# Expert numbers read behind down-projections and states, and tiles moved by four places

## The chip, the cores and the metric

One core of a Trainium2 chip. The metric is the device time of one execution in microseconds; the median of three runs of the kernel before is 497.48 us (497.19 to 498.09). Engines: TensorE (PE) with a queue for matmuls and one for weight loads, VectorE (DVE), ScalarE (ACT), GpSimd (POOL), SyncE (SP), which issues transfers. Each engine has a sequencer that goes through its instructions in order: waits on semaphores, register arithmetic and loads of a register from memory (TENSOR_LOAD) are executed by the sequencer itself.

## The reference

Input x is (32, 256, 128) in float32: 8192 tokens of 128 numbers. Cut to what matters:

```python
xn = layernorm(x)
# attention, 16 heads, keys of 4, values of 8
q, k, v = xn @ Wq, xn @ Wk * 4 ** -0.5, xn @ Wv
log_gate = log_sigmoid(xn @ Wg1 @ Wg2) / 16
gate = silu(xn @ Wg + bg)
state = state * exp(log_gate) + k[:, None] * v[None, :]      # token by token, per sequence and head
o = q @ state
s = (gate * (o - mean(o)) * rsqrt(var(o) + eps)) @ Wo        # mean and var per head
# mixture of 8 experts, the best two of each token
logits = xn @ router_w.T
vals, idx = top_k(logits, 2); weights = softmax(vals)
y = sum over the two of weights * (gelu(xn @ w1[e]) @ w2[e])
out = x + s * silu(y)
```

## The kernel before

The tokens are 64 tiles of 128, in 16 blocks of four tiles (two sequences each). The work has three stretches.

First (to about 95 us) all blocks are normalised, transposed and routed. Each token belongs to one of 28 pairs of experts; GpSimd scatters the normalised rows with 64 indirect transfers into a table in memory (`slots`), sorted by pair. Since each pair's rows are padded to whole tiles, 91 tiles (SLOTS) of 128 rows come out of it. For each tile two numbers tell where its experts' weights begin (`expert_at`, one partition of SBUF).

Then come the steps k = 1 to 14 (FAR), each with eight places e = 0 to 7; each engine has its own function that walks over steps and places in a fixed order, and semaphores tie them together. In step k the attention of block k-1 is finished, the projections of block k+1 and the decays of block k are made: `past_sums` in place 1, `states` in places 1 to 4, `cross` in 3, `turn_go` in 2, `project` in 1, 2, 4 and 5, `decay` in 5, `out_proj` in 7. Beside that, each place takes one tile through the experts. `units(step, e, ahead)` tells which tile stands `ahead` places later (or earlier, if negative); tile 0 stands in step 3, place 0, and tile 90 in step 14, place 2. For tile u TensorE does:

- three places before it, for every second tile: `turn_slots` (L1208) transposes two tiles into `turn_ps`; `keep_slots` on VectorE (L945) splits them into a high and a low half, `slot_t`
- one place before it: `read_experts` (L1217) loads its two expert numbers into registers of the sequencer (two `value_load`). In places 0, 6 and 7 it stands ahead of the down-projection, in 2 to 5 behind it, in 1 behind the states
- in its place: `up` (L1221), 12 matmuls into `h_ps[u % 2]`, with addresses worked out from the registers; it waits for the gelu of tile u-2, which reads the same bank
- two places later: `down` (L1234), into `y_ps[u % 2]`

ScalarE does `gelu` in the tile's place, `weigh_first` two places later, the tanh of a pair (`silu_tanh`) three places behind its second tile; VectorE `add_second` and `silu_of`, GpSimd `send_back`, an indirect transfer into `mixed`. SP loads the tiles from `slots` in order, 14 ahead (RING), the first after all 64 scatters have landed.

In place 6 ScalarE changes its function table for the exponentials and logarithms of the decays and of the head norms, and changes it back ahead of the gelu of place 7.

The output gate of a block is made in three steps: `add_bias` adds bg to the projection (VectorE for blocks 0 to 2; GpSimd for block k+1 in place 7 of step k, and in place 6 of step 14), `gate_tanh` (ScalarE, place 2 of step k for block k) and `gate_silu`, the product (VectorE, place 3). `gate_out` uses it in place 7 of the following step.

After step 14 the last two blocks are finished, `mixed` is loaded back, multiplied with the attention and added to x.

Of the kernel before, what the change touches and what calls it, by code (L numbers as in the profile page):

```python
# [41 lines left out]
FIRST_STEP = 3  # L42
LENT = 2
UNITS = 8
# [6 lines left out]
def gla_moe_kernel(nc, x, Wq, Wk, Wg1, Wg2, Wv, Wg, bg, Wo, router_w, w1, w2, out):  # L51
# [9 lines left out]
    with ExitStack() as ctx:  # L61
# [136 lines left out]
        STATE_SLOTS = (1, 2, 3, 4)  # L198
        PAIRS_OF_SLOTS = (SLOTS + 1) // 2
        CONSTS = 44  # L200

# [4 lines left out]
        def units(step, e, ahead):  # L206

            at = 8 * (step - FIRST_STEP) + e + ahead
            u = UNITS * (at // 8) + at % 8
            return u if at % 8 < UNITS and 0 <= u < SLOTS else None  # L210
# [21 lines left out]
        LAST_UNIT_STEP = FIRST_STEP + (SLOTS + UNITS - 1) // UNITS - 1  # L232
# [112 lines left out]
        def _(pool):  # L345
# [91 lines left out]
            def send_back(u):  # L437
                wait(pool, silu_done, u // 2 + 1)
                pool.indirect_dma_start(mixed[:, :], bass.IndirectOffsetOnAxis(slot[u % RING][:, TOKEN:TOKEN + 1].bitcast(U32), 0),  # L439
                                        silu[u // 2 % SILU][:, u % 2, :], None).then_inc(mixed_out[u % RING], 16)  # L440

            pool.wait_ge(w_small, 16 * 9)
            for k in range(FAR + 1):
                for e in range(8):
                    u = units(k, e, -5)
                    if u is not None:
                        send_back(u)
                    if LENT <= k - 1 < blocks and e < 2:
                        outer(pool, k - 1, 2 + e)
                    if LENT <= k - 1 < FAR - 1 and e == 7:  # L450
                        gate_out(pool, k - 1)
                    if k == FAR and e == 6:
                        add_bias(pool, k + 1)
                    if LENT <= k < blocks and e == 6:
                        key_decay(pool, k)
                        query_decay(pool, k)
                        outer(pool, k, 0)
                    if LENT <= k < blocks and e == 7:
                        outer(pool, k, 1)
                    if LENT <= k < FAR and e == 7:  # L460
                        add_bias(pool, k + 1)
# [20 lines left out]
        def _(act):  # L482
# [102 lines left out]
            def step(k):  # L585
                for e in range(8):
# [22 lines left out]
                    if 1 <= k and e == 2:  # L609
                        gate_tanh(k)  # L610
                    if e in PROJ_SLOTS:
                        copy_proj(k + 1, PROJ_SLOTS.index(e))
                    if e == 6:
                        if k == FAR:
                            gate_tanh(k + 1)
                            act.preload_act_table_set("natural_log_exp_and_others")
                        exponentials(k - 1 if k >= 1 else None, k, k + 1)
                        if k < FAR:
                            act.preload_act_table_set("gelu_and_others")
# [66 lines left out]
        def _(dve):  # L686
# [336 lines left out]
            for k in range(FAR + 1):  # L1023
                for e in range(8):
                    u = units(k, e, 3)
                    if u is not None and u % 2 == 0:
                        keep_slots(u // 2)
# [5 lines left out]
                    if 1 <= k < FAR and e == 6:  # L1033
                        negative_abs(k + 1)
                    if k == FAR and e == 5:
                        negative_abs(k + 1)
                    if 1 <= k and e == 5:
                        head_var(k - 1)
# [14 lines left out]
                    if 1 <= k <= LENT and e == 0:  # L1053
                        add_bias(dve, k)
                    if 1 <= k and e == 3:
                        gate_silu(k)
                    if lent(k) and e == 6:
                        key_decay(dve, k)
                        query_decay(dve, k)
                        outer(dve, k, 0)  # L1060
                    if lent(k) and e == 7:
                        outer(dve, k, 1)
                    if k == 0 and e == 7:
                        add_bias(dve, 0)
# [33 lines left out]
        def _(pe):  # L1098
# [169 lines left out]
            def step(k):  # L1268
                for e in range(8):
                    if k == FIRST_STEP - 1 and e == 5:  # L1270
                        pe.wait_ge(table_done, 1)
                        pe.wait_ge(w1_split, 2)
                        pe.wait_ge(w2_loaded, 16 * FH)
                    u = units(k, e, 3)
                    if u is not None and u % 2 == 0 and e != 1:
                        turn_slots(u // 2)
                    if units(k, e, 0) is not None:
                        up(units(k, e, 0))
                    u = units(k, 1, 3)
                    if u is not None and u % 2 == 0 and e == 0:  # L1280

                        turn_slots(u // 2)
                    if 2 <= k and e == 7:
                        out_proj(k - 2, misc_ps[1])
                    if units(k, e, 1) is not None and e in (0, 6, 7):
                        read_experts(units(k, e, 1))
                    if units(k, e, -2) is not None:
                        down(units(k, e, -2))
                    if units(k, e, 1) is not None and e in (2, 3, 4, 5):
                        read_experts(units(k, e, 1))  # L1290
# [7 lines left out]
                    if units(k, e, 1) is not None and e == 1:  # L1298
                        read_experts(units(k, e, 1))
# [4 lines left out]
                    if e == 5:  # L1304
                        decay(k)

# [74 lines left out]
```

## Time and profile before

| | |
|---|---|
| median of the runs | 497.48 us |
| the profiled execution | 496.19 us, its span 494.3 us |
| PE busy | 364.4 us (74%) |
| DVE busy | 350.1 us (71%) |
| POOL busy | 306.1 us (62%) |
| ACT busy | 277.3 us (56%) |
| chain that ended last | PE 53%, DVE 15%, issue 14%, POOL 8%, ACT 7% |
| largest group on PE | y_ps L1239, the down-projections, 102.7 us busy, 20.6 us idle ahead of them |
| TENSOR_LOADs of expert numbers (L1218) | 182, two for each tile |

The span runs from the first to the last instruction; 1.9 us of the time lie around it. "Busy" of an engine doesn't count what its sequencer does by itself. An idle time is put down to the semaphore that came last among those waited for.

### The profile page before, as it was taken

To read this page: it belongs to the slowest core of one execution; us is meant where nothing else is said; L and a number is where in the kernel's file an instruction comes from. 1 tells how busy PE (TensorE), PEld (TensorE's weight loads), DVE (VectorE), ACT (ScalarE), POOL (GpSimd) and SP (SyncE) were. 2 spreads that over 40 slices of the span, in tenths; PEclk is the share of its full clock that TensorE was granted. 3 is DMA by queue.
4 is the path that set the end of the run, shared out by engine and by line. 5 is a ranking of instruction groups with operands and counts; after the bars stand their busy time and mean duration, and the time that the engine had idled before them with its cause. 6 is when DMAs were issued, how large, how long until landed. Compare 5 with 4: busy or idle time off the path is not lost.

```text
span 494.3 us, 11449 instructions
## 1 busy us (share of the span) xinstructions
PE 364.4 (74%) x2909; PEld 272.8 (55%) x2909; DVE 350.1 (71%) x807; ACT 277.3 (56%) x608; POOL 306.1 (62%) x340
## 2 busy tenths in 40 slices
PE   0534245565789898989898989899898989875542
PEld 0423122222458676777777776777776767753222
DVE  7986878587676767768584858575767677474995
ACT  1565164424467656675758485747666665744342
POOL 5618877777062838475656648384838474667971
PEclk9999999586999999999999999999999999995875
DMA  5976111233210110212111111111011211011847
GB/s 148 262 210 111 44 44 55 83 114 113 54 33 23 29 50 28 56 31 56 31 53 34 52 33 50 39 41 51 28 56 29 56 28 33 18 34 56 294 124 216
DMA packets 49931, 35.82 MB, mean 72 GB/s; under 512 B 6681, under 2 KB 45345, under 8 KB 49873
## 3 DMA queue, kind: packets, MB, share of 16 engines
q1 hardware_dynamic: 44912, 24.83, 18.4%
q0 software_dynamic: 4960, 10.27, 6.7%
q8 instruction: 30, 0.49, 0.4%
q14 instruction: 29, 0.23, 0.2%
HBM read 16.93 MB, written 18.14 MB: 71 GB/s over the span
## 4 chain that ended last, share of the span: by engine, by line
PE 53%; DVE 15%; issue 14%; POOL 8%; ACT 7%; SPq 1%; DMA 1%; DVEq 0%; POOLq 0%; ACTq 0%
PE y_ps L1239 15%; PE state_ps L1169 10%; PE h_ps L1229 4%; POOL slots L419 3%; PE h_ps L1231 3%; PE h_ps L1230 3%; DVE qs L899 2%; PE misc_ps L1205 2%; PE misc_ps L1107 2%; ACT row L487 2%; PE misc_ps L1265 2%; PE misc_ps L1109 1%; PE misc_ps L1108 1%; PE turn_ps L1212 1%; PE misc_ps L1178 1%
## 5 line engine op out<-in xcount | busy, mean ns | idle before, releaser
L439 POOL DMA_INDIRECT mixed<-silu,slot x91 | 91.9, 1010 | 101.5 <-DVE silu L969 88.5
L1239 PE MATMUL y_ps<-w_sb,h_act 128*128 x728 | 102.7, 284 | 20.6 <-ACT h_act L566 9.5
L1239 PEld LDWEIGHTS y_ps<-w_sb,h_act 128*128 128x128 f32 x728 | 88.4, 191 | 28.0 <-issue 27.5
L959 DVE SCALAR_TENSOR_TENSOR mix<-y_ps,slot,ya 128x128 f32<-128x128 f32 x91 | 31.8, 349 | 76.0 <-ACT ya L571 75.8
L419 POOL DMA_INDIRECT slots<-row,place_u x64 | 64.5, 1007 | 30.8 <-issue 19.0
L1169 PE MATMUL state_ps<-kv,tri 128*128 128x512 f32 x120 | 68.2, 652 | 13.3 <-DVE qs L899 11.6
L566 ACT ACTIVATE h_act<-h_ps 128x512 f32<-128x512 f32 x91 | 54.4, 598 | 31.9 <-PE h_ps L1231 30.2
L506 ACT ACTIVATE proj<-misc_ps 128x448 f32<-128x448 f32 x64 | 34.5, 540 | 58.7 <-PE misc_ps L1109 58.7
L1229 PE MATMUL h_ps<-slot_t,w_hi 128*128 128x128 f16 x364 | 66.0, 219 | 1.5 <-issue 1.0
L1230 PE MATMUL h_ps<-slot_t,w_hi 128*128 128x128 f16 x364 | 65.9, 219 | 0.0
L1231 PE MATMUL h_ps<-slot_t,w_lo 128*128 128x128 f16 x364 | 65.9, 219 | 0.0
L302 POOL TENSOR_TENSOR kv<-k_dec,proj 128x512 f32<-128x512 f32 x56 | 61.5, 1103 | 1.3 <-PE h_ps L1169 0.7
L899 DVE TENSOR_TENSOR qs<-state_ps,q_dec 128x512 f32<-128x512 f32 x58 | 39.7, 684 | 18.3 <-PE state_ps L1169 12.8
L571 ACT ACTIVATE ya<-y_ps,slot 128x128 f32<-128x128 f32 x91 | 33.4, 367 | 28.9 <-PE y_ps L1239 28.7
L907 DVE TENSOR_REDUCE o<-qs 128x128 f32<-128x512 f32 x60 | 41.2, 686 | 2.0
L487 ACT ACTIVATE row<-xs,shift,rstd 128x128 f32<-128x128 f32 x56 | 22.6, 481 | 33.6 <-DVE shift L734 33.6
L1229 PEld LDWEIGHTS h_ps<-slot_t,w_hi 128*128 x364 | 36.5, 100 | 5.8 <-issue 4.5
L1230 PEld LDWEIGHTS h_ps<-slot_t,w_hi 128*128 x364 | 35.6, 98 | 5.4 <-issue 3.6
L969 DVE SCALAR_TENSOR_TENSOR silu<-mix_t,mix 128x256 f32<-128x256 f32 (+1 forms) x46 | 38.3, 832 | 0.0
L1231 PEld LDWEIGHTS h_ps<-slot_t,w_lo 128*128 x364 | 35.6, 98 | 0.0
L1169 PEld LDWEIGHTS state_ps<-kv,tri 128*128 128x128 f32 x120 | 21.1, 207 | 21.8 <-issue 20.8
L309 POOL TENSOR_TENSOR k_dec<-proj,e_neg 128x256 f32<-128x256 f32 x14 | 10.1, 722 | 33.7 <-ACT span_dec L515 22.0
(269 smaller groups left out, 801.8 us busy)
## 6 DMA issues: line engine op xcount, KB each, us to landing
slot<-slots SPq DMA_DIRECT2D x91, 65.5 KB, 1.8
xs<-in_L_attn_inputs_dram SPq DMA_DIRECT2D x32, 128.0 KB, 2.7
out_dram<-xs SPq DMA_DIRECT2D x32, 128.0 KB, 2.0
slots<-pad SPq DMA_DIRECT2D x55, 65.5 KB
back<-mixed SPq DMA_DIRECT2D x7, 256.0 KB, 2.9
mixed<-silu,slot POOLq DMA_INDIRECT x91, 2.3
w_raw<-in_L_ffn_w_dram SPq DMA_DIRECT2D x1, 1024.0 KB, 7.4
w_sb<-in_L_ffn_w_dram SPq DMA_DIRECT2D x2, 512.0 KB, 9.1
```

Source lines behind the costliest of these rows:

```text
L302: eng.tensor_tensor(kv[i][:, :].rearrange("p (h v k) -> p h v k", h=HEADS, v=DV), kk, vv, ALU.mult).then_inc(kv_done, 1)
L419: pool.indirect_dma_start(slots[:, :], bass.IndirectOffsetOnAxis(place_u[:, t:t + 1], 0), row[:, t, :], None).then_inc(sent[t // TILES], 16)
L439: pool.indirect_dma_start(mixed[:, :], bass.IndirectOffsetOnAxis(slot[u % RING][:, TOKEN:TOKEN + 1].bitcast(U32), 0), silu[u // 2 % SILU][ ...
L566: act.activation(h_act[u % 3][:, :], h_ps[u % 2][:, :], ACT.Gelu).then_inc(gelu_done, 1)
L899: dve.tensor_tensor(qs[i % 2][:, :].rearrange("p (h v k) -> p h v k", h=HEADS, v=DV), bank[:, :].rearrange("p (h v k) -> p h v k", h=HEADS ...
L907: dve.tensor_reduce(o_of(b)[:, i, :].rearrange("p (h v) -> p h v", h=HEADS), qs[i % 2][:, :].rearrange("p (h v k) -> p h v k", h=HEADS, v= ...
L969: dve.scalar_tensor_tensor(out=silu[v % SILU][:, 0:n, :], in0=mix_t[v % 2][:, 0:n, :], scalar=1.0, in1=mix[v % 2][:, 0:n, :], op0=ALU.add, ...
L1169: pe.matmul(bank[:, :], tri[:, :], kv[i][:, :], start=True, stop=True).then_inc(state_done, 1)
L1229: pe.matmul(dst, w1_hi[f][:, w], xh, start=True, stop=False)
L1230: pe.matmul(dst, w1_hi[f][:, w], xl, start=False, stop=False)
L1231: m = pe.matmul(dst, w1_lo[f][:, w], xh, start=False, stop=True)
L1239: m = pe.matmul(y_ps[u % 2][:, i * P:(i + 1) * P], h_act[u % 3][:, (2 * i + f) * P:(2 * i + f + 1) * P], w2_sb[f][:, bass.ds(experts[u][i] ...
```

## The change

- Tile 0 stands in step 2, place 4, four places sooner. `turn_slots(0)` opens that place, `up(0)` and `turn_slots(1)` close it; the wait for the tables goes from place 5 to place 1 of step 2.
- Four places hold no tile: place 7 of steps 4, 7, 10 and 13. Tile 90 stands where it stood. Behind each free place the pairs change from odd to even places or back.
- Expert numbers are read in places 1 to 5 alone: behind the down-projection of places 2, 3, 4 and 5 for the tiles 1, 2, 3 and 4 places ahead, and behind the states of places 1, 2, 3 and 4 for those 1, 2, 3 and 4 places ahead. Places 1 to 5 so hold 1, 2, 2, 2 and 1 reads; places 6, 7 and 0 none.
- `add_bias` of block k is in place 4 of step k on GpSimd (in place 0 of step 14), `gate_tanh` in place 5, `gate_silu` in place 6 ahead of `add_second`; `negative_abs` also goes ahead of `add_second`. In step 14 tanh and product stay; the bias of block 15 goes from GpSimd to VectorE, place 5. The biases of blocks 0, 1 and 2 on VectorE are at place 0 of step 0 and place 2 of steps 1 and 2.

```diff
-FIRST_STEP = 3
+FIRST_STEP, FIRST_PLACE = 2, 4
-UNITS = 8
...
+        READ_BEHIND_DOWN, READ_BEHIND_STATE = {2: 1, 3: 2, 4: 3, 5: 4}, {1: 1, 2: 2, 3: 3, 4: 4}
...
+        FREE_PLACES = [8 * (step - FIRST_STEP) + 7 - FIRST_PLACE for step in (4, 7, 10, 13)]
...
-            at = 8 * (step - FIRST_STEP) + e + ahead
-            u = UNITS * (at // 8) + at % 8
-            return u if at % 8 < UNITS and 0 <= u < SLOTS else None
+            at = 8 * (step - FIRST_STEP) + e - FIRST_PLACE + ahead
+            u = at - sum(p < at for p in FREE_PLACES)
+            return u if at not in FREE_PLACES and 0 <= u < SLOTS else None
+
+        def pair_to_turn(step, e):
+
+            if step == FIRST_STEP and e < FIRST_PLACE:
+                return None
+            u = units(step, e, 3)
+            return u // 2 if u is not None and u % 2 == 0 else None
...
# GpSimd
+                    if LENT < k and e == (4 if k < FAR else 0):
+                        add_bias(pool, k)
...
-                    if k == FAR and e == 6:
-                        add_bias(pool, k + 1)
...
-                    if LENT <= k < FAR and e == 7:
-                        add_bias(pool, k + 1)
...
# ScalarE
-                    if 1 <= k and e == 2:
+                    if k == FAR and e == 2:
                         gate_tanh(k)
                     if e in PROJ_SLOTS:
                         copy_proj(k + 1, PROJ_SLOTS.index(e))
+                    if 1 <= k < FAR and e == 5:
+                        gate_tanh(k)
...
# VectorE
-                    u = units(k, e, 3)
-                    if u is not None and u % 2 == 0:
-                        keep_slots(u // 2)
+                    if k == FIRST_STEP and e == FIRST_PLACE:
+                        keep_slots(0)
+                    if pair_to_turn(k, e) is not None:
+                        keep_slots(pair_to_turn(k, e))
+                    if 1 <= k < FAR and e == 6:
+                        negative_abs(k + 1)
+                        gate_silu(k)
...
                     if k == FAR and e == 5:
                         negative_abs(k + 1)
+                        add_bias(dve, k + 1)
...
-                    if 1 <= k and e == 3:
+                    if k == FAR and e == 3:
                         gate_silu(k)
+                    if k == FIRST_STEP and e == FIRST_PLACE:
+                        keep_slots(1)
...
# TensorE
-                    if k == FIRST_STEP - 1 and e == 5:
+                    starts = k == FIRST_STEP and e == FIRST_PLACE
+                    if k == FIRST_STEP and e == 1:
                         pe.wait_ge(table_done, 1)
                         pe.wait_ge(w1_split, 2)
                         pe.wait_ge(w2_loaded, 16 * FH)
...
+                    if starts:
+                        turn_slots(0)
...
-                    if units(k, e, 1) is not None and e in (0, 6, 7):
-                        read_experts(units(k, e, 1))
                     if units(k, e, -2) is not None:
                         down(units(k, e, -2))
-                    if units(k, e, 1) is not None and e in (2, 3, 4, 5):
-                        read_experts(units(k, e, 1))
+
+                    if e in READ_BEHIND_DOWN and units(k, e, READ_BEHIND_DOWN[e]) is not None:
+                        read_experts(units(k, e, READ_BEHIND_DOWN[e]))
...
                         states(k - 1, n, state_ps, 4 * (k - 1) + n)
-                    if units(k, e, 1) is not None and e == 1:
-                        read_experts(units(k, e, 1))
+                    if e in READ_BEHIND_STATE and units(k, e, READ_BEHIND_STATE[e]) is not None:
+                        read_experts(units(k, e, READ_BEHIND_STATE[e]))
...
+                    if starts:
+                        up(0)
+                        turn_slots(1)
```

## Rows read from the trace of the kernel before

**Rows 1.** Two stretches: length, busy us (x instructions) by engine, PEclk, DMA, GB/s.
```profile
111.00:137.10 26.10, 16.88 (x72) 9.23 (x72) 17.66 (x34) 13.18 (x28) 11.36 (x14) 0.80 0.30 83
...
242.00:268.60 26.60, 24.26 (x217) 19.65 (x216) 18.16 (x37) 17.35 (x39) 16.18 (x17) 1.00 0.15 42
```

**Rows 2.** TensorE's sequencer, 241.8 to 268.4: count, ns min/median/max, first and last start.
```profile
L1218 PEldq TENSOR_LOAD <-expert_at x16: 296/303/357, 243.9 to 267.1; - x16
...
L1229 PEldq FUSED_REGOPS  x16: 37/42/42, 242.0 to 265.8; - x16
L1229 PEldq ALU_OP  x16: 32/32/32, 242.4 to 266.1; - x16
...
L1231 PEldq ALU_OP  x32: 32/32/32, 242.1 to 266.2; - x32
...
L1239 PEldq ALU_OP  x17: 32/32/32, 241.8 to 268.2; - x17
L1239 PEldq FUSED_REGOPS  x16: 37/37/42, 243.2 to 268.1; - x16
...
L204 PEldq EVENT_SEMAPHORE  x34: 51/51/51, 241.9 to 268.4; - x34
```

**Rows 3.** The same, one read in place 5, and the waits around one up-projection.
```profile
L1218 PEldq TENSOR_LOAD <-expert_at x2: 296/297/298, 257.4 to 258.1; - x2
...
L204 PEldq EVENT_SEMAPHORE  x2: 51/51/51, 245.4 to 246.5; - x2
```

**Rows 4.** TensorE in order of time: start, us, what, [idle before, releaser].
```profile
261.60 1.15 PE L1239 MATMUL y_ps<-w_sb,h_act 128*128 x8 [0.56 <-issue]
...
267.95 1.15 PE L1239 MATMUL y_ps<-w_sb,h_act 128*128 x8 [1.11 <-ACT h_act L566]
```

**Rows 5.** ScalarE in order of time, from the gelu of place 6 on.
```profile
155.65 0.60 ACT L566 ACTIVATE h_act<-h_ps 128x512 f32<-128x512 f32 x1 [0.59 <-PE h_ps L1231]
...
261.08 0.60 ACT L566 ACTIVATE h_act<-h_ps 128x512 f32<-128x512 f32 x1 [0.71 <-PE h_ps L1231]
261.57 0.41 ACT L578 ACTIVATE mix_t<-mix 128x256 f32<-128x256 f32 x1
...
264.08 0.18 ACT L515 ACTIVATE span_dec<-misc_ps 128x1 f32<-128x1 f32 x1
264.41 0.42 ACT L533 ACTIVATE kg_neg<-kg_neg 128x256 f32<-128x256 f32 x1
...
266.74 0.60 ACT L566 ACTIVATE h_act<-h_ps 128x512 f32<-128x512 f32 x1
...
267.48 0.60 ACT L560 ACTIVATE row<-misc_ps 128x512 f32<-128x512 f32 x1
...
419.30 0.60 ACT L566 ACTIVATE h_act<-h_ps 128x512 f32<-128x512 f32 x1 [0.71 <-PE h_ps L1231]
```

**Rows 6.** VectorE and GpSimd in order of time, same step and the next.
```profile
263.96 0.41 DVE L750 SCALAR_TENSOR_TENSOR kg_neg<-proj 128x256 f32<-128x256 f32 x1
...
267.89 0.41 DVE L969 SCALAR_TENSOR_TENSOR silu<-mix_t,mix 128x256 f32<-128x256 f32 x1
...
271.48 2.15 DVE L969 SCALAR_TENSOR_TENSOR silu<-mix_t,mix 128x256 f32<-128x256 f32 x1
...
272.08 1.27 POOL L325 TENSOR_TENSOR proj<-proj,bg_all 128x512 f32<-128x512 f32 x1
```

**Rows 7.** Step 2: SP's issues, time to landing of tiles and send-backs, fourth states.
```profile
126.03 13.50 SPq L272 DMA_DIRECT2D slot<-slots  x13
...
DMA to landing us min/median/max: 1.8/2.3/3.7
...
128.84 1.10 PE L1169 MATMUL state_ps<-kv,tri 128*128 128x512 f32 x2 [0.93 <-DVE qs L899]
```

**Rows 8.** Step 14: ScalarE in order of time; a piece of the last chain.
```profile
446.14 0.63 ACT L544 ACTIVATE gate_t<-proj 128x512 f32<-128x512 f32 x1 [2.70 <-POOL proj L325]
...
432.98 1.10 PE state_ps L1169 x2
```

More of the change, by code:

```diff
@@ L1032, in _ @@
                         silu_of(u // 2)
-                    if 1 <= k < FAR and e == 6:
-                        negative_abs(k + 1)
                     if k == FAR and e == 5:
                         negative_abs(k + 1)
+                        add_bias(dve, k + 1)
                     if 1 <= k and e == 5:
@@ L1052, in _ @@
                         gate_silu(0)
-                    if 1 <= k <= LENT and e == 0:
+                    if k == 0 and e == 0:
+                        add_bias(dve, 0)
+                    if 1 <= k <= LENT and e == 2:
                         add_bias(dve, k)
-                    if 1 <= k and e == 3:
+                    if k == FAR and e == 3:
                         gate_silu(k)
+                    if k == FIRST_STEP and e == FIRST_PLACE:
+                        keep_slots(1)
                     if lent(k) and e == 6:
@@ L1062, in _ @@
                         outer(dve, k, 1)
-                    if k == 0 and e == 7:
-                        add_bias(dve, 0)
                     if k == FAR and e == 7:
@@ L1273, in step @@
                         pe.wait_ge(w2_loaded, 16 * FH)
[L1274 to L1277, printed above, removed]
+                    if starts:
+                        turn_slots(0)
+                    v = pair_to_turn(k, e)
+                    if v is not None and e != 1:
+                        turn_slots(v)
+                    if units(k, e, 0) is not None and not starts:
                         up(units(k, e, 0))
-                    u = units(k, 1, 3)
-                    if u is not None and u % 2 == 0 and e == 0:
-                        turn_slots(u // 2)
+                    v = pair_to_turn(k, 1)
+                    if v is not None and e == 0:
+                        turn_slots(v)
                     if 2 <= k and e == 7:
                         out_proj(k - 2, misc_ps[1])
-                    if units(k, e, 1) is not None and e in (0, 6, 7):
-                        read_experts(units(k, e, 1))
                     if units(k, e, -2) is not None:
                         down(units(k, e, -2))
-                    if units(k, e, 1) is not None and e in (2, 3, 4, 5):
-                        read_experts(units(k, e, 1))
+                    if e in READ_BEHIND_DOWN and units(k, e, READ_BEHIND_DOWN[e]) is not None:
+                        read_experts(units(k, e, READ_BEHIND_DOWN[e]))
                     if 1 <= k and e == 1:
```

1 line of the change is left out of this document (removed).

## The prediction

> **What bounds the kernel now.** I read the stage table first, then the three compute engines inside one steady step, and last the instructions of TensorE's own sequencer. A step is eight places, 26.2 to 26.5 us; I use the step from 241.9 to 268.4 us and name places p0 to p7. In its stretch TensorE shows 24.26 us of work in 26.6 at the full clock [rows 1], which reads as an engine bound by its matmuls. The sequencer rows say otherwise. In one step it executes 16 TENSOR_LOADs, 64 register instructions for the up-projections (16, 16 and 32), 33 for the down-projections and 34 semaphore waits [rows 2]. A read of a tile's two expert numbers is two of these loads: the first starts at 257.4 and the second at 258.1 [rows 3], so a load with its register work takes 0.65 us and a read 1.3. The eight register instructions of one up-projection fill the time between the waits at 245.4 and 246.5 [rows 3], 0.115 us each and 0.13 for the wait. The sum is 8 x 1.3 + (64 + 33) x 0.115 + 33 x 0.13 = 10.4 + 11.2 + 4.3 = 25.9 of 26.5 us. The sequencer is full in every place, and 0.65 us of the rest is it waiting for the array (my sum of the holes longer than one instruction). The matmuls only follow it.
>
> Where the array then stands idle: 0.56 us before the down-projection of p6 and 1.11 in p0 [rows 4], a little in p7. These are the places whose read stands ahead of the down-projection. The trace puts the 1.11 down to ScalarE's h_act; but the gelu that it needs started at 261.08 [rows 5], so that is the read.
>
> The second loop is ScalarE's. The gelu of p6 starts at 261.08; behind it stand a table load, the exponentials and logarithms, a second table load, and the gelu of p7 at 266.74, 0.60 long [rows 5]: done 6.26 us after the first one began. The up-projection of the next p1 takes the same PSUM bank and waits for it. The sequencer reached that wait at 268.4 [rows 2], 1.05 us later than the gelu ended, because it had three reads (3.9 us) to do in p6, p7 and p0. So these three reads lie beside the tables of ScalarE, and the five others are in the open.
>
> **The change part by part.**
>
> *The reads.* Their number stays. Those of p6, p7 and p0 go to p2, p3 and p4, behind the states; p1 to p5 then hold 1, 2, 2, 2, 1. Before: from the wait at 241.9 to the end of the read of p5 (258.1 + 0.65 = 258.75) the sequencer needs 16.85 us with five reads. With eight it needs 16.85 + 3.9 = 20.75, less the holes in which it now waits for the array, 0.65 at most: 20.1 to 20.75. I take 20.1, since an array that is less far behind will not hold it up. From that end to the next gelu of p6 (projection, decay, up-projection on the array) 261.08 - 258.75 = 2.33 us, unchanged. The sequencer goes from 258.75 to p1's wait at 268.4 in 9.65 us; 1.4 of it are the rest of p5 and the up-projection of p6, 3.9 the three reads that leave, and 4.4 us remain for p6, p7 and p0. But it must stop at p1's wait until the gelu of p7 is done.
>
> *ScalarE's stretch* becomes a little shorter. kg_exp waits at 264.41 for VectorE's kg_neg (263.96 + 0.41) [rows 5, 6]; the change puts kg_neg first in p6, and 0.28 us goes (the function before it began at 264.08; 0.05 is the pitch): 6.26 - 0.28 = 5.98. In the steps in which the pairs are turned at even places (5 to 7 and 11 to 13) the tanh of the pair leaves p6, 0.41 us at 261.57 [rows 5]: 5.57. With 0.05 for the semaphore:
> new step = 5.98 + 0.05 + 20.1 + 2.33 = 28.45, or 28.0 with even pairs, against (419.30 - 155.65) / 10 = 26.37 from gelu to gelu over ten steps [rows 5].
> So the array gets its 1.7 us of holes back and the sequencer loses more: 2.6 us idle in front of p1, less 0.65.
>
> *The four free places* (p7 of steps 4, 7, 10, 13). A read less in p4, 1.3. With no gelu in p7 the wait of p1 is open; what comes last is then keep_attn on ScalarE behind the second table load, on which past_sums waits, about 6.3 us after the mark (267.48 + 0.60 - 261.08 = 7.0 [rows 5], less the 0.28 and less 0.49 for the gelu that isn't there), where the full step is at 7.7: 6.03, and 1.65 in which the sequencer issues up- and down-projection. In some of them VectorE's silu, held by POOL, takes back 0.3 to 0.7. I take 1.15. Three free places count between step 3 and 13, four missing reads do.
> Steps 3 to 13: 3 x 28.45 + 4 x 28.0 + (28.45 + 28.0 + 28.45 - 3 x 1.15) - 4 x 1.3 = 85.35 + 112.0 + 81.45 - 5.2 = 273.6. Before 263.65. **+10.0 us.**
>
> *Four places sooner.* SP issues the first load of a slot at 126.03, then 13 in 13.5 us, 1.09 apart; they land 1.8 to 3.7 us later [rows 7]. So slot 1 is there at 129.2 to 129.5 and the first turn, which now stands ahead of the states of p4 in step 2, ends at 129.7. Behind it: a read, to 130.7, where the states went at 128.84 [rows 7]; states, a read, projection, up(0), to 133.5; turn, then two VectorE instructions for the second pair, to 134.8; the third turn in p5 waits for these; up(1), a read (137.3); then 2.33 us: the gelu of p6 of step 2 at 139.6. One full step with 5.6 us of ScalarE (no pair there yet) later, 139.6 + 28.1 = 167.7, is that of step 3, against 155.65. **+12.0 us.** The wait for the table, now in p1, holds the projections of p1 behind it, but was met long before; SP's queue is not passed by anything.
>
> *Gate bias, tanh, product.* POOL's bias, 1.27 us at 272.08 [rows 6], goes to p4, where POOL then only waits for a silu of VectorE; VectorE's silu at 271.48 took 2.15 us and ended with it, against 0.41 at 267.89 [rows 6]. It now ends with the outer product, 11.0 behind the mark, and with past and one product of VectorE the states of p2 may go at 12.2; the sequencer reaches them at 12.4 (6.03 + 3.3 for p1 + 3.0 in p2). The tanh (0.63 long [rows 8], 0.52 to the next) has 0.71 us of idle ScalarE ahead of the gelu of p6 [rows 5]; the product of VectorE stands in p6, where it waits for ya behind the table load. In steady steps: nothing, -0.3 to +0.3 a step.
> *The end.* In step 14 the tanh of block 15 starts at 446.14 behind POOL's bias, ahead of a table load on which key and query decay of POOL wait [rows 8]. VectorE does that bias 1.6 us earlier. And step 14 begins with a free place behind it: its second states, 432.98 [rows 8], are 13.7 us behind the mark 419.30; now about 12.1. **-3.2 us**, between -1 and -4.5.
>
> *Sum.* +10.0 + 12.0 - 3.2 = +18.8 on the profiled 496.19 us (span 494.3 and 1.9 around it): 515.0. The median of the runs is 1.29 higher: 516.3. What I can't price (holes that may not close, VectorE's waits) has both signs; I say 515. Of the steps +-0.5 us over ten, start +-2, end +-1.5: 508 to 522.
>
> **The rivals.**
> (a) *The reads are hidden; the array becomes the bound.* Place: p2 to p4. If the sequencer were far enough ahead, states and down-projection (1.1 us each [rows 4, 7]) would cover both reads, and the step would lose all its holes: 24.3 us by the busy time [rows 1]. Steps 3 to 13: 243 less four tiles of 1.7 (estimated from the distance of starts) = 236, -27; start +8, end -3: 496.2 - 22 = 474, 475.5 at the median. It decides from the point where two reads (2.6 us) cost less sequencer time than the array works in the place (3.2 to 4.1). For it: the read of p5 leaves no idle time in the trace. Against: the sequencer needs 4.5 to 4.8 us there. **0.04.**
> The Trainium skill ("TensorE: Matmul & The Clock Gate", section "Architectural detail: the array is 16× 32×32, not 1× 128×128") gives TensorE's queue a depth of 64; with that much in it a read would find several microseconds of queued work. No row here shows a lead over 0.93 us, and depth doesn't help an instruction stream that is slower than the array.
> (b) *The sequencer is the bound, but ScalarE's stretch doesn't stop it in front of p1.* The step is then 26.37 - 0.65 = about 25.8, three free places give 1.7 each and four reads 1.3: 258 - 10.3 = 247.7, -16.0; start +9.5, end -3.2: -9.7, 488 at the median. It decides if the gelu of p7 is done 4.4 us behind that of p6 instead of 6.0. **0.05.**
> (c) *No change,* within 0.2% (about what a measurement here can tell): a half of (b)'s effect. **0.02.**
> (d) *Slower by less,* 499 to 508: the sequencer regains more in p1 to p5 than 0.65 us (a wait is cheaper when already met), or step 2 costs half. **0.15.**
> (e) *The clock falls as well.* From 111 to 137 us the mean clock is 0.80 of 2.4 GHz, with 16.88 us of array work in 26.1 [rows 1], so it stood at 1.2 GHz for a part, and the array had waited for VectorE there; with 2.6 us less work beside it, it might fall in steady steps too. The 2.33 us of array-bound work would double, +2.3 in each such step; in all ten +23: 523 to 538. Against: no idle over 1.5 us follows from the numbers above. **0.06.**
>
> **How the numbers follow.** My own case has 0.68 at 508 to 522. Range 500 to 523: it leaves out (a), (b), (c), (e) and edges. Faster by over 0.2%: 0.09; within: 0.02; slower: 0.89.
>
> **What the profile would show.** Right: TENSOR_LOADs in pairs of reads in p2 to p4; the step 27.6 to 28.9 us from gelu to gelu; no array idle before the down-projections of p6 and p0, a new one before the up-projection of p1, ended by ScalarE's h_act, 0.6 us or more, and scattered ones of 0.3 to 1 us in p2 to p5; the first up-projection near 132.5; the mark of step 3 near 167; kg_exp without a wait. Wrong: steps under 26.4 (then the sequencer has time that I counted as full), a first gelu of step 3 before 162 (then the start), or a lowered clock between 140 and 440 us.

## The result and the profile after

| | before | after |
|---|---|---|
| median of the runs | 497.78 us (497.19 to 499.64, 4 runs) | 525.16 us (524.66 to 528.63, 4 runs) |
| profiled execution, its span | 496.19, 494.3 us | 524.83, 523.0 us |
| ratio | | 1.0558, 95% interval 1.0504 to 1.0612 |

The changed kernel is 5.6% slower. The forecast was 515 us, 500 to 523: the sign and the mechanism came true, the size did not; the time lies 2 us outside the range. The page of the changed kernel: the engines, then the groups of down-projection (L1253), gelu (L573) and the first matmuls of the up-projections (L1243), with busy time, mean, and the idle time ahead of them.

```profile
PE 379.4 (73%) x2909; PEld 274.3 (52%) x2909; DVE 358.0 (68%) x808; ACT 276.2 (53%) x608; POOL 309.3 (59%) x339
...
L1253 PE MATMUL y_ps<-w_sb,h_act 128*128 x728 | 101.3, 282 | 0.3
...
L573 ACT ACTIVATE h_act<-h_ps 128x512 f32<-128x512 f32 x91 | 54.7, 602 | 58.4 <-PE h_ps L1245 56.1
...
L1243 PE MATMUL h_ps<-slot_t,w_hi 128*128 128x128 f16 x364 | 69.5, 221 | 6.6 <-ACT h_act L573 5.7
```

The 20.6 us that the array stood idle ahead of the down-projections are gone (0.3 us). In exchange TensorE now waits for ScalarE's gelu ahead of up-projections. I date the steps by their mark, the start of the gelu in place 6, as the forecast did. ScalarE in order of time, the marks of steps 2, 3 and 13:

```profile
144.06 0.60 ACT L573 ACTIVATE h_act<-h_ps 128x512 f32<-128x512 f32 x1 [1.45 <-PE h_ps L1245]
...
172.67 0.60 ACT L573 ACTIVATE h_act<-h_ps 128x512 f32<-128x512 f32 x1 [0.40 <-PE h_ps L1245]
...
452.37 0.60 ACT L573 ACTIVATE h_act<-h_ps 128x512 f32<-128x512 f32 x1 [0.40 <-PE h_ps L1245]
```

Before, step 3 had its mark at 155.65 and step 13 at 419.30 [rows 5]. So three pieces of time make the 28.7 us between the spans:

| | before | after | difference | forecast |
|---|---|---|---|---|
| to the mark of step 3 | 155.65 | 172.67 | +17.0 | +12.0 |
| steps 3 to 13 | 263.65 | 279.70 | +16.05 | +10.0 |
| from there to the end | 75.0 | 70.6 | -4.4 | -3.2 |

Where the step's time sits. From mark to mark, two full steps (pairs turned at even places, then at odd ones), to set beside 26.60 us with 24.26 of TensorE's work in [rows 1]; columns as there:

```profile
228.45:257.16 28.71, 25.24 (x215) 19.40 (x215) 19.50 (x36) 17.08 (x39) 16.34 (x16) 1.00 0.14 40
...
311.85:340.51 28.66, 25.05 (x215) 19.32 (x215) 17.98 (x37) 17.12 (x38) 16.65 (x17) 1.00 0.14 39
```

The sequencer's 16 loads of expert numbers in the second of these steps, and ScalarE from its mark on:

```profile
L1232 PEldq TENSOR_LOAD <-expert_at x16: 295/302/316, 319.8 to 337.5; - x16
```
```profile
311.85 0.60 ACT L573 ACTIVATE h_act<-h_ps 128x512 f32<-128x512 f32 x1 [0.40 <-PE h_ps L1245]
...
314.86 0.18 ACT L522 ACTIVATE span_dec<-misc_ps 128x1 f32<-128x1 f32 x1
314.91 0.44 ACT L540 ACTIVATE kg_neg<-kg_neg 128x256 f32<-128x256 f32 x1
...
315.96 1.28 ACT L628 ACT_TABLE_LOAD   x1
317.25 0.60 ACT L573 ACTIVATE h_act<-h_ps 128x512 f32<-128x512 f32 x1
```

The reads begin 8 us behind the mark; none lies in the 6.0 us in which ScalarE goes through its two tables (5.40 to the second gelu, 0.60 for it; kg_exp no longer waits). TensorE in the same step, the places at which it was idle and what it waited for:

```profile
318.08 0.23 PE L1243 MATMUL h_ps<-slot_t,w_hi 128*128 128x128 f16 x1 [0.81 <-ACT h_act L573]
...
324.30 1.10 PE L1183 MATMUL state_ps<-kv,tri 128*128 128x512 f32 x2 [0.31 <-DVE qs L908]
...
329.17 0.67 PE L1219 MATMUL misc_ps<-past,q_turned 128*128 128x256 f32 x2 [0.42 <-issue]
...
333.69 1.10 PE L1183 MATMUL state_ps<-kv,tri 128*128 128x512 f32 x2 [0.63 <-issue]
...
338.29 0.35 PE L1121 MATMUL misc_ps<-wall_hi,xt 128*128 128x448 f16 x1 [0.59 <-issue]
```

The up-projection of place 1 waits for the gelu of place 7, and from there on "issue" stands ahead of states, cross and projection: the array has caught up with its instruction stream and waits for it.

The start is the other half. TensorE in step 2, place 4: the new turn of the first two slots, the states behind it, the next projection. Then the granted clock in four stretches (columns as in [rows 1]).

```profile
129.57 0.33 PE L1226 MATMUL turn_ps<-ident,slot 128*128 128x128 f32 x1 [4.11 <-DMA slot<-slots]
130.71 0.48 PE L1226 MATMUL turn_ps<-ident,slot 128*128 128x128 f32 x1 [0.81 <-DMA slot<-slots]
132.08 2.05 PE L1183 MATMUL state_ps<-kv,tri 128*128 128x512 f32 x2 [0.89 <-issue]
...
140.23 0.53 PE L1121 MATMUL misc_ps<-wall_hi,xt 128*128 128x448 f16 x1 [1.20 <-issue]
```
```profile
125.00:130.00 5.00, 0.80 (x3) 0.14 (x1) 1.38 (x2) 0.00 (x0) 0.59 (x1) 0.99 0.12 34
130.00:137.00 7.00, 5.32 (x20) 2.75 (x20) 2.69 (x6) 0.43 (x1) 0.00 (x0) 0.52 0.25 64
137.00:140.00 3.00, 1.13 (x14) 0.96 (x14) 1.64 (x4) 1.53 (x4) 0.00 (x0) 1.00 0.24 63
140.00:144.00 4.00, 3.77 (x22) 3.12 (x23) 2.02 (x5) 1.24 (x3) 0.00 (x0) 0.57 0.21 56
```

TensorE stands 4.11 us in front of the first slot; then its clock is at the lower level, 1.2 GHz, nearly through 130 to 137 us and for much of 140 to 144. The states take 2.05 us instead of 1.10 [rows 7].

### The profile page after: what moved, and what is told of

It is laid out like the page before. It is cut to its first block, busy times and chain, and to the rows that moved or that the text cites. A ratio compares the mean times of both kernels' runs of the same rounds, so it can differ in the third digit from the quotient of the medians.

```text
span 523.0 us, 11449 instructions
## 1 busy us (share of the span) xinstructions
PE 379.4 (73%) x2909; PEld 274.3 (52%) x2909; DVE 358.0 (68%) x808; ACT 276.2 (53%) x608; POOL 309.3 (59%) x339
## 4 chain that ended last, share of the span: by engine, by line
PE 44%; issue 14%; DVE 6%; ACT 5%; POOL 5%; DMA 1%; SPq 0%; DVEq 0%; ACTq 0%; POOLq 0%
PE y_ps L1253 12%; PE state_ps L1183 8%; PE h_ps L1243 4%; PE h_ps L1245 3%; PE h_ps L1244 3%; DVE silu L978 3%; PE misc_ps L1121 2%; ACT L628 2%; PE turn_ps L1226 2%; PE misc_ps L1122 2%; PE misc_ps L1123 2%; PE misc_ps L1219 1%; PE misc_ps L1265 1%; PE misc_ps L1279 1%; POOL kv L311 1%
## 5 line engine op out<-in xcount | busy, mean ns | idle before, releaser
L448 POOL DMA_INDIRECT mixed<-silu,slot x91 | 94.4, 1038 | 125.1 <-DVE silu L978 113.7
L1253 PE MATMUL y_ps<-w_sb,h_act 128*128 x728 | 101.3, 282 | 0.3
L1253 PEld LDWEIGHTS y_ps<-w_sb,h_act 128*128 128x128 f32 x728 | 88.5, 191 | 4.3 <-issue 1.3
L573 ACT ACTIVATE h_act<-h_ps 128x512 f32<-128x512 f32 x91 | 54.7, 602 | 58.4 <-PE h_ps L1245 56.1
L428 POOL DMA_INDIRECT slots<-row,place_u x64 | 66.2, 1035 | 30.8 <-issue 19.0
L1243 PE MATMUL h_ps<-slot_t,w_hi 128*128 128x128 f16 x364 | 69.5, 221 | 6.6 <-ACT h_act L573 5.7
L1244 PE MATMUL h_ps<-slot_t,w_hi 128*128 128x128 f16 x364 | 69.3, 220 | 0.0
L1245 PE MATMUL h_ps<-slot_t,w_lo 128*128 128x128 f16 x364 | 69.3, 220 | 0.0
L578 ACT ACTIVATE ya<-y_ps,slot 128x128 f32<-128x128 f32 x91 | 33.6, 370 | 24.0 <-PE y_ps L1253 23.8
L1243 PEld LDWEIGHTS h_ps<-slot_t,w_hi 128*128 x364 | 36.4, 100 | 18.0 <-issue 14.2
L978 DVE SCALAR_TENSOR_TENSOR silu<-mix_t,mix 128x256 f32<-128x256 f32 (+1 forms) x46 | 43.6, 948 | 0.0
L1121 PE MATMUL misc_ps<-wall_hi,xt 128*128 128x448 f16 x64 | 24.8, 387 | 14.6 <-issue 11.1
```

Source lines behind the costliest of these rows:

```text
L428: pool.indirect_dma_start(slots[:, :], bass.IndirectOffsetOnAxis(place_u[:, t:t + 1], 0), row[:, t, :], None).then_inc(sent[t // TILES], 16)
L573: act.activation(h_act[u % 3][:, :], h_ps[u % 2][:, :], ACT.Gelu).then_inc(gelu_done, 1)
L978: dve.scalar_tensor_tensor(out=silu[v % SILU][:, 0:n, :], in0=mix_t[v % 2][:, 0:n, :], scalar=1.0, in1=mix[v % 2][:, 0:n, :], op0=ALU.add, ...
L1243: pe.matmul(dst, w1_hi[f][:, w], xh, start=True, stop=False)
L1244: pe.matmul(dst, w1_hi[f][:, w], xl, start=False, stop=False)
L1245: m = pe.matmul(dst, w1_lo[f][:, w], xh, start=False, stop=True)
```

## The experiments

Twelve kernels, each timed beside the kernel before on the same chip; the kernel before had medians of 497.6 to 499.2 us there, so times of different groups compare to within 1.6 us. "Step" is the mean time from mark to mark where all full steps agree.

**The reads alone.** The kernel before with this edit only (the wait for the tables also goes from place 5 to place 4 of step 2, since the first read comes sooner):

```diff
-                    if units(k, e, 1) is not None and e in (0, 6, 7):
-                        read_experts(units(k, e, 1))
...
-                    if units(k, e, 1) is not None and e in (2, 3, 4, 5):
-                        read_experts(units(k, e, 1))
+                    if e in READ_BEHIND_DOWN and units(k, e, READ_BEHIND_DOWN[e]) is not None:
+                        read_experts(units(k, e, READ_BEHIND_DOWN[e]))
...
-                    if units(k, e, 1) is not None and e == 1:
-                        read_experts(units(k, e, 1))
+                    if e in READ_BEHIND_STATE and units(k, e, READ_BEHIND_STATE[e]) is not None:
+                        read_experts(units(k, e, READ_BEHIND_STATE[e]))
```

> The kernel before with the reads of the expert numbers alone at their new places (none in places 6, 7 and 0; 1, 2, 2, 2, 1 in places 1 to 5). Theory S: TensorE's sequencer bounds the step, and the three reads that leave lay beside ScalarE's table loads, where they cost almost nothing. By the marks of the changed kernel (28.7 us a full step with a pair in place 6) the steps 3 to 13 take 10 x 28.7 = 287 against 263.65, so +20 to +25 us: 517 to 523. Rival T (the loss of the changed kernel comes from its start and its free places, the reads are neutral or a gain): 490 to 500.

Measured: 537.86 us, ratio 1.080 (1.072 to 1.088). This is slower than the whole change, and beyond what either theory gave. Every step took 30.0 us. The window of one step, VectorE's silu in place 1 of it, and the states of place 2 that follow on TensorE:

```profile
279.50:309.42 29.92, 25.14 (x215) 19.41 (x215) 18.99 (x36) 17.04 (x39) 16.14 (x17) 1.00 0.14 37
```
```profile
288.88 3.17 DVE L970 SCALAR_TENSOR_TENSOR silu<-mix_t,mix 128x256 f32<-128x256 f32 x1
291.97 0.47 DVE L885 SCALAR_TENSOR_TENSOR past<-misc_ps,span_dec,same_head 128x256 f32<-128x256 f32 x1
292.37 0.68 DVE L900 TENSOR_TENSOR qs<-state_ps,q_dec 128x512 f32<-128x512 f32 x1
```
```profile
293.19 1.10 PE L1170 MATMUL state_ps<-kv,tri 128*128 128x512 f32 x2 [1.34 <-DVE qs L900]
```

A third loop takes over here. The silu takes 3.17 us where the same instruction takes 0.41 elsewhere [rows 6]; behind it wait past, qs and then the states of place 2. What I had taken from the changed kernel's own steps (28.7) holds only with the gate's moves beside it.

**The reads put back.** The changed kernel with `read_experts` at its old places.

> The changed kernel with its reads at the places of before. Theory S: steps at 26.3 us again, start +13 to +16, a free place gives its read of 1.3 and little more, so -5 in all, end -4: 501 to 507. Rival T (the reads are not the cause): 520 to 527, as the changed kernel.

Measured: 500.83 us, ratio 1.004 (1.001 to 1.008). The reads are worth 24 us, nearly all of the loss. Mark to mark, a full step and one with the free place of step 7:

```profile
245.51:271.54 26.03, 23.83 (x213) 19.38 (x214) 19.43 (x37) 17.19 (x38) 16.33 (x16) 1.00 0.16 43
271.54:295.75 24.21, 22.23 (x193) 17.38 (x192) 17.43 (x36) 15.85 (x35) 15.14 (x15) 1.00 0.14 38
```

The mark of step 3 is at 168.12, 12.5 us later than before, and steps 3 to 13 take 257.1 us, 6.6 less.

**The gate's moves alone.** The kernel before with the hunks of `add_bias`, `gate_tanh`, `gate_silu` and `negative_abs`.

> The kernel before with only gate bias, tanh, product and kg_neg at their new places. Steady steps lose 0.28 us of ScalarE's stretch behind place 6, which is not what ends last there while the sequencer has three reads to do: no change of the step. At the end VectorE does the bias of block 15 earlier: -1.6. So 495 to 498. If kg_exp's wait or VectorE's silu was on the path: 3 us less again, 492 to 494. If the tanh in place 5 delays the gelu of place 6: over 500.

Measured: 494.17 us, ratio 0.989 (0.982 to 0.997). The profiled span is 494.6 us, the step 26.4, the end 75.0, all as before: no piece of the trace moved by more than 0.3 us. The profiled execution was the slowest of the four (496.51 us), so the trace doesn't show where the 1% of the runs would come from, and I count it as open. The bias of block 15, issued earlier, gave nothing at the end.

**The reads made lighter.** The kernel before, with one line changed:

```diff
-                experts[u] = [pe.value_load(expert_at[0:1, i * P + u:i * P + u + 1], min_val=0, max_val=P * (EXPERTS - 1))
+                experts[u] = [nc.values_load(expert_at[0:1, i * P + u:i * P + u + 1], engines=[mybir.EngineType.PE],
+                                             min_val=0, max_val=P * (EXPERTS - 1),
+                                             skip_runtime_bounds_check_because="the table holds expert numbers times 128")
```

> The kernel before, each expert number read by a TENSOR_LOAD alone, without the range check's instructions that followed it. No transfer, matmul, place or order differs. Theory S: a read takes 0.6 to 0.7 us in place of 1.3, some 4.8 us of sequencer time a step less; the array's 24.26 us then bound the step, with some holes, at 24.3 to 25: 10 steps x (26.37 - 24.7) = -17, start and end another -2 to -4: 474 to 481. If the array or the waits for other engines bound the step and the sequencer's fullness is only a reflection: 494 to 498.

Measured: 491.08 us, ratio 0.982 (0.975 to 0.990): a gain, but a third of what theory S gave. All ten steps took 25.86 or 25.87 us, which is a loop of fixed instructions and no longer a full sequencer. GpSimd and VectorE in one step, and the states of place 2 that wait behind them:

```profile
318.00 1.29 POOL L332 TENSOR_TENSOR go<-o_n,gate 128x512 f32<-128x512 f32 x1
319.22 1.08 POOL L302 TENSOR_TENSOR kv<-k_dec,proj 128x512 f32<-128x512 f32 x1
320.25 1.27 POOL L325 TENSOR_TENSOR proj<-proj,bg_all 128x512 f32<-128x512 f32 x1
321.69 1.01 POOL L439 DMA_INDIRECT mixed<-silu,slot  x1 [0.17 <-issue]
```
```profile
318.69 3.13 DVE L969 SCALAR_TENSOR_TENSOR silu<-mix_t,mix 128x256 f32<-128x256 f32 x1
321.74 0.47 DVE L884 SCALAR_TENSOR_TENSOR past<-misc_ps,span_dec,same_head 128x256 f32<-128x256 f32 x1
```
```profile
322.96 1.10 PE L1169 MATMUL state_ps<-kv,tri 128*128 128x512 f32 x2 [1.30 <-DVE qs L899]
```

It is the third loop again. The silu, with both inputs in SBUF, begins beside `go`, stays through `kv` and the bias, and ends when GpSimd has no tensor operation left. The Trainium skill ("SBUF — State Buffer", section "🔬 SBUF: two separate sides") says that VectorE and GpSimd share one pair of ports, which an operation of either holds for its whole length while the other is fully blocked. The trace agrees (3.13 against 0.41 us).

**Lighter reads and the gate's moves together.**

> The kernel before, with the reads without their range check and with gate bias, tanh, product and kg_neg at the places of the changed kernel. In the run of the lighter reads alone every step took 25.87 us and TensorE's sequencer stood 2.18 us in front of the states of place 2, behind VectorE's silu of 3.13 us, which ended with POOL's two kv and the bias between them. Theory S: the bias (1.27 us) leaves that stretch, the step falls to 24.5 to 24.7, just over the array's own 24: 10 x 1.25 less, so 476 to 480. If something else ends last at once (ScalarE's tables, 25.6 or more): 487 to 491.

(The trace has one kv, not two, beside the 3.13 us: go, kv and the bias.) Measured: 474.14 us, ratio 0.952 (0.946 to 0.958). The step is 24.39 us, 1.48 less than with the lighter reads alone. The window, and VectorE's silu of the same place, now without the bias to wait out:

```profile
300.58:324.97 24.39, 23.80 (x214) 19.44 (x215) 17.65 (x37) 17.01 (x39) 16.35 (x17) 1.00 0.16 45
```
```profile
309.75 1.91 DVE L969 SCALAR_TENSOR_TENSOR silu<-mix_t,mix 128x256 f32<-128x256 f32 x1
```

TensorE has 23.8 us of work in 24.4. The same gate's moves moved no step while the reads filled the sequencer, and are worth 1.5 us a step once they don't.

**The changed kernel with lighter reads.**

> The changed kernel with the reads without their range check: nothing else differs. Theory S: from the wait in place 1 to the next gelu of place 6 the sequencer needs 8 x 0.6 = 4.8 us less than 22.6, but the array's own work holds that stretch at 19 to 20; with 6.0 of ScalarE ahead of it 25.3 to 26 a step: 10 x -2.3, start -3, 496 to 502. If the loss sits in the start, the free places or the gate's moves: 518 to 525.

Measured: 484.32 us, ratio 0.975 (0.968 to 0.983), 12 us below my interval. A range check less for each number takes 41 us off the changed kernel and 20 off the kernel before with the gate's moves. Against the changed kernel the mark of step 3 comes 8.7 us sooner (164.0), where I expected 3, and steps 3 to 13 take 248.2 us, 31.5 less, where I expected 23. I had bounded a full step by 25.3 to 26; the steps without a free place take 24.60 to 25.73, 25.1 on average. One of the shorter ones:

```profile
312.31:337.00 24.69, 23.78 (x215) 19.26 (x215) 17.20 (x36) 17.01 (x39) 16.56 (x17) 1.00 0.17 46
```

**One read more, in place 7 or in place 3.** The changed kernel, with eleven reads added; the edit for place 7 is shown, the one for place 3 stands behind the states and repeats the read of that place:

```diff
+                    if units(k, e, 1) is not None and e == 7 and k > FIRST_STEP:
+                        read_experts(units(k, e, 1))
```

> The changed kernel with one read more in place 7 of each step from 3 on (11 in all; its result isn't used). Theory S: it lies in the 2.7 us in which the sequencer now waits for ScalarE in front of places 0 and 1: within 3 us of the changed kernel, 524 to 528. If every instruction of the sequencer costs the same wherever it stands: +14, 538 to 541.

> The changed kernel with one read more in place 3 of each step from 3 on (11 in all, its result isn't used): the same instructions as in the run with place 7. Theory S: in the open, 1.3 us each, +14 us: 537 to 541. If reads are hidden behind the array's states there: 524 to 528.

Measured: 525.00 us with place 7 (ratio 1.057, 1.049 to 1.066), 538.91 with place 3 (1.082, 1.074 to 1.091). The same eleven reads cost nothing beside ScalarE's tables and 13.8 us in the open, 1.25 each. From the marks of steps 3 to 13, between which ten of the reads lie, it is 280.0 and 293.7 us, against 279.7, which makes 1.4 each. One full step of each:

```profile
309.49:338.16 28.67, 25.20 (x215) 19.44 (x215) 18.00 (x37) 17.12 (x38) 16.64 (x17) 1.00 0.14 39
```
```profile
318.74:348.74 30.00, 26.46 (x215) 20.06 (x215) 17.48 (x37) 17.00 (x39) 16.41 (x16) 0.94 0.14 38
```

Two of the ten steps with the read in place 3 ran at a granted clock of 0.94, the one shown among them. It is no longer than its like at 1.00 (30.10 and 30.18 us); the other was 0.7 to 1.1 us longer than its like, so a small part of the 1.4 is the clock.

**Reads and gate's moves without the new tiling.** The edit of the first experiment and that of the third, on the kernel before.

> The kernel before with the reads and the gate's instructions at their new places, with the old start and no free places. Theory S: this holds the whole loss of the steady steps: 10 full steps of 28.66 us (the changed kernel's odd pairs) in place of 26.37 are +23, the start +2 to +3 by reads, the end -4: 515 to 520. It also tells what the gate's moves are worth once the reads stand in places 1 to 5: against the run of the reads alone (30.0 us a step) -1.3 a step. Rival: the changed kernel's loss is that of its early start and its parity; then 500 to 508.

Measured: 524.31 us, ratio 1.054 (1.048 to 1.060), 4 us over my interval and the time of the whole change. Steps 3 to 13 take 287.44 us, 28.74 each, where the reads alone made 30.0: the gate's moves are worth 1.25 us a step there.

```profile
304.01:332.80 28.79, 25.19 (x215) 19.36 (x215) 18.04 (x37) 17.11 (x39) 16.67 (x17) 1.00 0.14 39
```

**The early start without free places.** The changed kernel with the reads at their old places and `FREE_PLACES = []`.

> The changed kernel with its reads at the places of before and no place left free, so that the last tile comes four places sooner. Theory S: a tile's place costs TensorE's sequencer the same wherever it stands, and the early start costs 12.5 us in any case: start 168.1, ten steps of 26.2 to 26.4, end about 70: 501 to 505, as with the free places. If the free places carry a gain of their own: 507 to 511. If the end shortens by more than four places' sequencer work: below 498.

Measured: 502.78 us, ratio 1.011 (1.005 to 1.016). Step 3 has its mark at 167.75, the steps are 26.35, and the end is 69.2 us. Among the steps and at the end a tile's place costs the same wherever it stands: with and without free places the times are alike (500.83, 502.78).

**Two places sooner instead of four.**

```diff
-FIRST_STEP, FIRST_PLACE = 2, 4
+FIRST_STEP, FIRST_PLACE = 2, 6
...
-        FREE_PLACES = [8 * (step - FIRST_STEP) + 7 - FIRST_PLACE for step in (4, 7, 10, 13)]
+        FREE_PLACES = [8 * (step - FIRST_STEP) + 7 - FIRST_PLACE for step in (7, 13)]
```

> The changed kernel with its reads at the places of before, the tiles beginning two places sooner than before instead of four (place 6 of step 2) and two places left free (steps 7 and 13) instead of four. With four, the gelu of place 6 of step 3 came at 168.12 instead of 155.65, +12.5, or 3.1 a tile. Theory P: a tile costs its sequencer work of 3.1 us in step 2 too; two are +6.2, that gelu at 161.9, two free places -3.8 in all: 496 to 498. Theory Q: a part of the 12.5 us is the wait for the first slots, on which TensorE stands in place 4 of step 2 while its clock falls; in place 6 the slots are there, so two tiles cost 3 to 5 us, that gelu at 158.5 to 160.5, and the time is 493 to 496.

Measured: 495.19 us, ratio 0.994 (0.991 to 0.997). Step 3 has its mark at 158.71, 3.1 us later than before, where four places cost 12.5; mark and time are those of theory Q. TensorE in the run with four places sooner and old reads, then the first turn and the mark with two:

```profile
129.62 0.47 PE L1226 MATMUL turn_ps<-ident,slot 128*128 128x128 f32 x1 [4.95 <-DMA slot<-slots]
130.86 0.48 PE L1226 MATMUL turn_ps<-ident,slot 128*128 128x128 f32 x1 [0.76 <-DMA slot<-slots]
132.25 2.04 PE L1183 MATMUL state_ps<-kv,tri 128*128 128x512 f32 x2 [0.91 <-issue]
```
```profile
130.46 0.42 PE L1226 MATMUL turn_ps<-ident,slot 128*128 128x128 f32 x2
```
```profile
158.71 0.60 ACT L573 ACTIVATE h_act<-h_ps 128x512 f32<-128x512 f32 x1 [0.21 <-PE h_ps L1245]
```

In place 6 the turns find their slots there. So the first two of the four tiles cost 9.4 us, the other two 3.1. How much of the 9.4 is the wait and how much the lower clock behind it, no run separates.

**The best version.** Lighter reads, the gate's moves, and the silu of place 1 behind the first read of the states:

```diff
-                    if u is not None and (u % 2 == 1 or u == SLOTS - 1):
+                    due = u is not None and (u % 2 == 1 or u == SLOTS - 1)
+                    if due and e != 1:
                         silu_of(u // 2)
...
+                    if due and e == 1:
+                        silu_of(u // 2)
```

> The kernel of the lighter reads and the gate's moves, and VectorE's silu of the pair in place 1 behind the first read of the states instead of ahead of past. There the sequencer still stood 0.96 us in front of the states of place 2, behind that silu. Theory S: the step falls from 24.39 to the array's 24.0 or a little over: -2 to -4 us, 470 to 472. If POOL's scatter, which waits for the silu, then delays its kv: 474 to 480.

Measured: 471.72 us, ratio 0.947 (0.942 to 0.952), 26 us below the kernel before. The step is 24.08 us, and past no longer waits behind the silu:

```profile
298.63:322.70 24.07, 23.55 (x214) 19.37 (x215) 17.57 (x37) 17.00 (x38) 16.33 (x17) 1.00 0.17 46
```
```profile
308.12 0.48 DVE L884 SCALAR_TENSOR_TENSOR past<-misc_ps,span_dec,same_head 128x256 f32<-128x256 f32 x1 [0.24 <-ACT q_turned L581]
308.68 0.69 DVE L899 TENSOR_TENSOR qs<-state_ps,q_dec 128x512 f32<-128x512 f32 x1
309.40 0.69 DVE L907 TENSOR_REDUCE o<-qs 128x128 f32<-128x512 f32 x1
310.00 1.98 DVE L969 SCALAR_TENSOR_TENSOR silu<-mix_t,mix 128x256 f32<-128x256 f32 x1
```

The intervals of this version and the one without the later silu overlap (0.942 to 0.952, 0.946 to 0.958); that the last edit gains is shown by the steps (24.39 to 24.08), not by the times.

## Why the forecast was right in its sign and wrong in its size

Two terms of the sum were mis-sized: the full step, for which I took 28.45 or 28.0 us and which took 28.7, and the start, for which I took +12.0 us and which took +17.0. The free places and the end are smaller misses.

**The bound** held. The sequencer was full: with reads of 0.7 us instead of 1.3 the kernel became faster, and one read more in the open cost 1.25 us (1.4 by the marks). Rival (a), reads hidden by the array, is dead by the same run: its extra read stood in place 3, behind states and a down-projection. Rivals (b) and (c) fall with the steps of 28.7 us, and (d) too, since neither did the sequencer regain more nor did the start cost half. Rival (e) is wrong for the steady steps of the changed kernel:

```profile
144.00:475.00 331.00, 288.36 (x2415) 220.79 (x2414) 217.34 (x414) 198.81 (x442) 189.38 (x185) 1.00 0.13 35
```

The start has a small piece of it: the 0.57 from 140 to 144 us is a lowered clock behind 140, which the forecast had named as a sign of being wrong. With the read added in place 3, two steady steps had 0.94.

**ScalarE's stretch** held to the hundredth. Forecast, 5.98 us from mark to the gelu's end plus 0.05; measured 5.40 + 0.60, and the sequencer's wait ends 6.04 behind the mark in both odd steps that I read. The pair of extra reads shows that one read of place 7 lies wholly under this cover. That all three reads of places 6, 7 and 0 (3.9 us) did is not shown: the forecast itself left 2.6 us idle there, and charged the rest to the step.

**The full step** failed by one term. "Less the holes in which it now waits for the array, 0.65 at most: 20.1 to 20.75. I take 20.1." In the run of reads and gate's moves that stretch took 20.42 us, and the rest 2.33, as forecast: half of the holes stayed. With pairs at even places two small terms were missing as well: the gelu of place 7 begins at 5.10, not 4.97, and a turn of two slots stands ahead of the up-projection of place 6 (2.59 us in place of 2.33). So 28.74 and 28.7 us came for 28.45 and 28.0. Ten full steps are 287.4 in place of the forecast's 282.25: +5.2.

**The free places** gave 287.44 - 279.70 = 7.74 us, forecast 3 x 1.15 + 4 x 1.3 = 8.65: +0.9. The term of the reads held: the four steps with a read less take 27.44 us on average, 1.3 under the full ones. The three with a free place take 27.91, so a free place is worth 0.83 us and not 1.15. With the 5.2 this is the 6.05 us by which the steps were missed.

**The start** failed by 5.0 us, from "the gelu of p6 of step 2 at 139.6" on: it came at 144.06. Half of it differs from execution to execution: the run with the read in place 7 issues the same instructions up to step 3, has the full clock from 140 to 145, and its marks are 141.61 and 170.01. That leaves 2.0 at the first mark and 0.3 in the step behind it. (The medians of the two kernels, 525.16 and 525.00 us, don't show this difference.) The experiments split the start in another way: four places sooner with the old reads cost 12.5 us, more than the whole forecast, and reads and gate's moves with the old start (mark of step 3 at 160.24) cost 4.6; together 17.1 of the 17.0. The first load of a slot was issued at 127.7, not at 126.03 as in [rows 7]. The other executions have it at 126.5 to 127.9 (127.8 with the old start and the new reads and gate, so the early start isn't the reason), and why it moves stays open; and the two turns wait for one slot each, 1.1 us apart, while the array's clock falls. I had the turn's end right (129.7 forecast, 129.9 and 131.2 for its two halves) for one slot, and priced what follows at the full clock.

**The end** came out at -4.4 for -3.2, but not by its reasons. The gate's moves alone left it at 75.0, and the reads back with gate and free places at 74.7. It falls to 71.4 only with reads and gate's moves together. What forms the end in between, no run separates.

**Gate bias, tanh, product:** "in steady steps: nothing". True with the old reads (26.4 for 26.4), and not a property of the edit: without it the new reads cost 1.25 us a step more. I had worked out that the states of place 2 may go at 12.2 us and are reached at 12.4, but not what the old place would have made of it.

The range failed with the terms. Each was given an error of both signs, but holes that don't close, turns that are left out and slots that land late all lengthen; the range allowed 8 us above 515, and they came to 5.2 + 0.9 + 5.0 - 1.2 = 9.9. Of the signs that the forecast named for the profile, those of the steady step all appeared; the first up-projection (135.0 for 132.5) and the mark of step 3 (172.7 for 167) did not come in time.

## What to carry to other kernels

Count an engine's sequencer instructions per loop (value loads, register work, waits) beside its busy time: here a full sequencer read in the profile like a full array (24.26 us of work in 26.60). Before moving such work, find what covers it where it stands: here eleven reads cost nothing in one place and 14 us in another. And price an edit beside the others of the same change, since a loop that is second today sets the value of an edit as soon as the first one moves.

## What the runs showed that I had not expected

- The check of a value's range costs nearly as much as the value (0.29 us and 0.36): a number is read by one load of 0.30 us, and with a FUSED_REGOPS (0.15) and a SEQ_ASSERT (0.02) behind it the next load starts 0.65 us later; without them 0.36. On 182 numbers that was 41 us of the changed kernel.
- An elementwise operation of VectorE with two SBUF inputs did not slip in between operations of GpSimd that stood back to back. It lost to three in a row (3.13 us in place of 0.41) and, without the bias, to two (1.91), so it ended with the last of them and not with the operation beside which it began.
- Waits of 4 to 5 us for the first slot were followed by a granted clock of 0.52 to 0.59 from 130 to 137 us (changed kernel, reads back, no free places), where states took 2.05 us instead of 1.10. The run of reads and gate's moves, without the early turns, had 0.50 from 130 to 135 as well, so the wait is not all of its cause. From 24 to 60 us the changed kernel's profiled execution ran at 0.50 of the full clock, that of before at 1.00, with 11.67 and 11.62 us of TensorE's recorded time in it. It doesn't show in the time either: with the reads put back that stretch ran at 1.00, and GpSimd's scatter behind it starts at 119.11 us, in the changed kernel at 119.09.
